# Attention PSUM banks dealt anew: pairwise maxima, one exponential per head, TensorE work in pieces

## The edit

Banks 0 and 1 hold scores, one bank per head; banks 2 to 5 hold maxima, two pairs of heads. VectorE takes the maxima of a pair in one instruction over two banks; ScalarE takes one exponential per head. TensorE waits, ahead of each phase, for the exponential of two phases earlier, and ahead of each pair for the maximum of two pairs earlier. The products with the values and the transposes of the context are issued in halves, the products between the two phases of a pair. Four waits of SyncE on st_ready ahead of the first loads of a stage are gone; counts of the semaphores follow.

```diff
-        self.st_ready = g.shared_sem("core_st_ready", 8 * nb)
-        self.exp_done = g.shared_sem("core_exp_done", 8 * nb)
-        self.mx_ready = g.shared_sem("core_mx_ready", H * nb)
-        self.mx_done = g.shared_sem("core_mx_done", H * nb)
+        self.st_ready = g.shared_sem("core_st_ready", H * nb)
+        self.exp_done = g.shared_sem("core_exp_done", H * nb)
+        self.mx_ready = g.shared_sem("core_mx_ready", 8 * nb)
+        self.mx_done = g.shared_sem("core_mx_done", 8 * nb)
...
-            return nc.tensor.matmul(g.bank[4 + a][:, first:first + kw], g.Q6[b.buf][rows, u, qt * P:(qt + 1) * P],
+            return nc.tensor.matmul(g.bank[2 + 2 * (u % 2) + a][:, first:first + kw], g.Q6[b.buf][rows, u, qt * P:(qt + 1) * P],
...
-            return nc.tensor.matmul(g.bank[2 * (u % 2) + a][:, self.offset[kt]:self.offset[kt] + n],
+            return nc.tensor.matmul(g.bank[a][:, self.offset[kt]:self.offset[kt] + n],
...
         def phase(bm, be, u, a):
 
-            if bm:
-                after(pe, self.mx_done, H * bm.no + 2 * u + a - 1)
+            if bm and a == 0:
+                after(pe, self.mx_done, 8 * bm.no + u - 1)
+            if be:
+                after(pe, self.exp_done, H * be.no + 2 * u + a - 1)
             for i in range(nqt):
                 start = self.bias is None or i == 0
                 if bm:
@@ -439,24 +441,21 @@
                 if be:
                     st = scores(be, u, 1 - a, i, start)
             if bm and self.bias is not None:
-                mx = add_bias(bm, g.bank[4 + a], False)
+                mx = add_bias(bm, g.bank[2 + 2 * (u % 2) + a], False)
             if be and self.bias is not None:
-                st = add_bias(be, g.bank[2 * (u % 2) + 1 - a], True)
-            if bm:
+                st = add_bias(be, g.bank[1 - a], True)
+            if bm and a == 1:
                 mx.then_inc(self.mx_ready.sem, 1)
-            if be and a == 1:
+            if be:
                 st.then_inc(self.st_ready.sem, 1)
 
-        def heads(bm, be, u):
+        def begin(bm, be, u):
 
             if bm and u == 0:
                 pe.wait_ge(*self.feat[bm.buf].at(bm.feat))
             if be:
                 if u % 4 == 0:
                     pe.wait_ge(*self.m_in[be.buf][u // 4].at((be.use + 1) * 32))
-                after(pe, self.exp_done, be.no * 8 + u - 1)
-            phase(bm, be, u, 0)
-            phase(bm, be, u, 1)
 
...
-        def values(b, grp):
-
-
-            if grp == 0:
-                pe.wait_ge(*self.va_ready.at(b.no + 1))
-            pe.wait_ge(*self.exp_done.at(b.no * 8 + 2 * grp + 2))
-            after(pe, self.ot_done, b.no * 4 + grp)
-            for kt in range(nqt):
-                lo, n = self.queries[kt]
-                for hh in range(4):
-                    last = nc.tensor.matmul(
-                        g.bank[6][PVW * hh:PVW * hh + PVW, lo:lo + n],
-                        g.VA[b.par][:, kt, 8 * (hh % 2) + 2 * grp + hh // 2, :],
-                        g.PT[grp % 2][:, hh, self.offset[kt]:self.offset[kt] + n],
-                        start=kt == 0, stop=kt == nqt - 1)
-            last.then_inc(self.pv_done.sem, 1)
-
-        def turn_context(b, qt):
-
-            after(pe, self.mts_done, self.m_turned)
-            after(pe, self.cx_done, self.turned)
-            pe.wait_ge(*self.ot_done.at(b.no * 4 + 4))
-            for grp in range(4):
+        def values(b, grp, kt):
+
+
+            if kt == 0:
+                if grp == 0:
+                    pe.wait_ge(*self.va_ready.at(b.no + 1))
+                pe.wait_ge(*self.exp_done.at(b.no * H + 4 * grp + 4))
+                after(pe, self.ot_done, b.no * 4 + grp)
+            lo, n = self.queries[kt]
+            for hh in range(4):
+                last = nc.tensor.matmul(
+                    g.bank[6][PVW * hh:PVW * hh + PVW, lo:lo + n],
+                    g.VA[b.par][:, kt, 8 * (hh % 2) + 2 * grp + hh // 2, :],
+                    g.PT[grp % 2][:, hh, self.offset[kt]:self.offset[kt] + n],
+                    start=kt == 0, stop=kt == nqt - 1)
+            if kt == nqt - 1:
+                last.then_inc(self.pv_done.sem, 1)
+
+        def turn_context(b, qt, half):
+
+            if half == 0:
+                after(pe, self.mts_done, self.m_turned)
+                after(pe, self.cx_done, self.turned)
+                pe.wait_ge(*self.ot_done.at(b.no * 4 + 4))
+            for grp in (2 * half, 2 * half + 1):
                 last = nc.tensor.transpose(g.bank[7][:, grp * P:(grp + 1) * P], g.OT[b.par][:, grp, qt * P:(qt + 1) * P],
                                            g.ident[:, :])
-            last.then_inc(self.cxt_ready.sem, 1)
-            self.turned += 1
+            if half == 1:
+                last.then_inc(self.cxt_ready.sem, 1)
+                self.turned += 1
 
         self.m_turned = self.turned = 0
 
         def step(j, bm, be, bc):
             for u in range(8):
-                heads(bm, be, u)
-                if u == 1:
-                    if be:
-                        after(pe, self.mts_done, self.m_turned)
-                        turn_m(be, 1)
-                    if bc:
-                        values(bc, 3)
-                elif u % 2 == 1 and be:
-                    values(be, u // 2 - 1)
+                begin(bm, be, u)
+                phase(bm, be, u, 0)
+                if be and u >= 2 and u % 2 < nqt:
+                    values(be, u // 2 - 1, u % 2)
+                if bc and u < nqt:
+                    values(bc, 3, u)
+                phase(bm, be, u, 1)
+                if be and u == 1:
+                    after(pe, self.mts_done, self.m_turned)
+                    turn_m(be, 1)
                 if bm and u == 5:
                     after(pe, self.mts_done, self.m_turned)
                     turn_m(bm, 0)
-                if bc and u % 4 == 3 and u // 4 < nqt:
-                    turn_context(bc, u // 4)
+                if bc and u % 4 >= 2 and u // 4 < nqt:
+                    turn_context(bc, u // 4, u % 2)
...
-                        act.wait_ge(*self.st_ready.at(be.no * 8 + u + 1))
                         if u % 2 == 0:
                             after(act, self.pv_done, be.no * 4 + grp - 1)
-                        nc.scalar.activation(g.PT[grp % 2][:, 2 * (u % 2):2 * (u % 2) + 2, 0:self.width],
-                                             g.bank2[u % 2][:, :, 0:self.width], ACT.Exp, scale=SCALE)\
-                          .then_inc(self.exp_done.sem, 1)
+                        for n, a in enumerate((1, 0)):
+                            act.wait_ge(*self.st_ready.at(be.no * H + 2 * u + n + 1))
+                            nc.scalar.activation(g.PT[grp % 2][:, 2 * (u % 2) + a, 0:self.width],
+                                                 g.bank[a][:, 0:self.width], ACT.Exp, scale=SCALE)\
+                              .then_inc(self.exp_done.sem, 1)
...
-            for a in range(2):
-                dve.wait_ge(*self.mx_ready.at(H * b.no + 2 * u + a + 1))
-                nc.vector.tensor_reduce(g.MS[:, 0:n, a, u], g.bank[4 + a][:, 0:n * w].rearrange("p (n k) -> p n k", n=n),
-                                        axis=AX_X, op=ALU.max, negate=True).then_inc(self.mx_done.sem, 1)
+            dve.wait_ge(*self.mx_ready.at(8 * b.no + u + 1))
+            nc.vector.tensor_reduce(g.MS[:, 0:n, :, u].rearrange("p n a -> p a n"),
+                                    g.bank2[1 + u % 2][:, :, 0:n * w].rearrange("p a (n k) -> p a n k", n=n),
+                                    axis=AX_X, op=ALU.max, negate=True).then_inc(self.mx_done.sem, 1)
 
...
-        self.bank2 = [PS[:, 2 * i:2 * i + 2, :] for i in range(2)]
+        self.bank2 = [PS[:, 2 * i:2 * i + 2, :] for i in range(3)]
...
-                sp.wait_ge(*core_a0.st_ready.at(8 * B))
```

More of the change, by code:

```diff
@@ L571, in maxima @@
             n, w = self.mx_blocks, P if self.causal else nqt * P
-            for a in range(2):
-                dve.wait_ge(*self.mx_ready.at(H * b.no + 2 * u + a + 1))
-                nc.vector.tensor_reduce(g.MS[:, 0:n, a, u], g.bank[4 + a][:, 0:n * w].rearrange("p (n k) -> p n k", n=n),
-                                        axis=AX_X, op=ALU.max, negate=True).then_inc(self.mx_done.sem, 1)
+            dve.wait_ge(*self.mx_ready.at(8 * b.no + u + 1))
+            nc.vector.tensor_reduce(g.MS[:, 0:n, :, u].rearrange("p n a -> p a n"),
+                                    g.bank2[1 + u % 2][:, :, 0:n * w].rearrange("p a (n k) -> p a n k", n=n),
+                                    axis=AX_X, op=ALU.max, negate=True).then_inc(self.mx_done.sem, 1)
         def join(b, half):
             four = slice(4 * half, 4 * half + 4)
-            dve.wait_ge(*self.mx_done.at(H * b.no + 8 * half + 8))
+            dve.wait_ge(*self.mx_done.at(8 * b.no + 4 * half + 4))
             nc.vector.tensor_tensor(g.MS[:, 1, :, four], g.MS[:, 1, :, four], g.MS[:, 2, :, four], ALU.min)\
@@ L634, in parts_of_m @@
             else:
```

(17 more changed lines are left out.)

## What the kernel has to compute

```python
# x: (8, 256, 128); 16 heads of 8 columns
x = _layernorm(x + _L0_attn_ref(x, ...))            # rotary attention      (core_a0)
x = _layernorm(x + _L0_xattn_ref(x, ctx, ctx))      # causal ALiBi          (core_x0)
x = _layernorm(x + _L0_ffn_ref(x, ...))             # a fraction of tokens  (core_f0)
x = _layernorm(x + _L1_attn_ref(x, ...))            # attention, own bias   (core_a1)
x = _layernorm(x + _L1_xattn_ref(ctx, ctx, x, mask, ...))  # masked         (core_x1)
x = _layernorm(x + _L1_ffn_ref(x, ...))             # experts, top 2 of 8
# each attention:
scores = jnp.einsum('bhqd,bhkd->bhqk', q, k) / jnp.sqrt(Dh)
attn = jax.nn.softmax(scores, axis=-1)
out = jnp.einsum('bhqk,bhkd->bhqd', attn, v)
```

## Where the time went without the edit

| What | Value |
|---|---|
| Median of 3 runs | 1119.14 us (1118.9 to 1121.42) |
| The profiled execution's own time | 1122.17 us |
| Its span in the profile | 1120.4 us |
| Mean granted TensorE clock, share of full | 0.821 |
| TensorE busy | 826.8 us (74%) |
| VectorE busy | 628.3 us (56%) |
| ScalarE busy | 520.2 us (46%) |
| GpSimd busy | 182.7 us (16%) |
| First to last row maximum (line 574) | 63.0 to 884.2 us |

### Its profile

One profiled execution on the slowest core, in us unless ns is written; L12 is line 12 of the kernel. 1 busy time (PEld: TensorE's weight loads), 2 busy tenths in 40 slices (PEclk: granted clock), 3 DMA queues, 4 the chain that ended last, 5 costly groups with the idle time before them and its releaser, 6 DMA issues.

```text
span 1120.4 us, 20492 instructions
## 1 busy us (share of the span) xinstructions
PE 826.8 (74%) x7236; PEld 458.8 (41%) x7237; DVE 628.3 (56%) x1590; ACT 520.2 (46%) x867; POOL 182.7 (16%) x312
## 2 busy tenths in 40 slices
PE   6167777389997636965847777479999972999970
PEld 3013334324443322434513334313333342999970
DVE  3277774366774733326257774446666435455567
ACT  2237776425555321323617776405555531566640
POOL 3421110101110020000501110120000006503214
PEclk9659999569999775557758999759999975999995
DMA  5842204342101023000522210152120051212212
GB/s 160 236 121 59 57 14 152 99 108 59 53 10 71 15 71 72 4 1 1 170 57 64 64 34 2 35 119 63 31 57 4 2 221 44 79 47 65 66 40 70
DMA packets 75656, 75.56 MB, mean 67 GB/s; under 512 B 21472, under 2 KB 65248, under 8 KB 74800
## 3 DMA queue, kind: packets, MB, share of 16 engines
q1 hardware_dynamic: 72400, 64.10, 20.7%
q0 software_dynamic: 3168, 10.29, 2.7%
HBM read 50.66 MB, written 23.13 MB: 66 GB/s over the span
## 4 chain that ended last, share of the span: by engine, by line
PE 62%; DVE 14%; issue 6%; SPq 5%; DMA 5%; POOL 4%; ACT 4%; POOLq 0%; DVEq 0%; ACTq 0%
PE PS L413 13%; PE PS L429 12%; PE PS L480 12%; PE PS L1611 7%; DVE MS L574 7%; PE PS L493 4%; PE PS L1621 4%; SPq L666 3%; PE PS L420 2%; DMA rows_q<-parts 2%; PE PS L173 1%; PE PS L827 1%; POOL experts_x L1522 1%; ACT X L858 1%; POOL parts L300 1%
## 5 line engine op out<-in xcount | busy, mean ns | idle before, releaser
L574 DVE TENSOR_REDUCE MS<-PS 128x2 f32<-128x512 f32 (+2 forms) x576 | 341.2, 615 | 164.8 <-PE PS L429 120.9
L550 ACT ACTIVATE BIG<-PS 128x1024 f32<-128x1024 f32 (+2 forms) x288 | 260.1, 907 | 218.2 <-PE PS L429 156.7
L413 PE MATMUL PS<-BIG 62*128 62x256 bf16 (+1 forms) x1088 | 218.0, 289 | 131.7 <-DVE MS L574 56.8
L420 PE MATMUL PS<-BIG 64*128 64x256 bf16 (+1 forms) x1088 | 199.8, 276 | 0.4 <-DMA BIG<-MT 0.4
L413 PEld LDWEIGHTS PS<-BIG 62*128 62x128 bf16 x1088 | 70.5, 97 | 282.3 <-issue 190.3
L480 PE MATMUL PS<-BIG,VA 128*32 128x256 f32 (+1 forms) x2176 | 144.9, 380 | 3.5 <-ACT OT L529 3.5
L1611 PE MATMUL PS<-OT,VA 128*128 128x128 f32 x736 | 96.4, 278 | 0.4 <-ACT OT L1668 0.4
L1611 PEld LDWEIGHTS PS<-OT,VA 128*128 128x128 f32 x736 | 91.1, 195 | 0.7 <-ACT OT L1668 0.7
L480 PEld LDWEIGHTS PS<-BIG,VA 128*32 128x32 f32 x2176 | 62.6, 112 | 51.3 <-issue 30.0
L639 POOL CAST MB<-MS 128x16 bf16<-128x16 f32 (+1 forms) x72 | 14.2, 197 | 416.6 <-DVE MS L574 326.0
L589 DVE RECIPROCAL rsum<-PS 128x16 f32<-128x16 f32 x68 | 17.5, 257 | 110.7 <-PE PS L493 110.7
(11 more groups left out here) (218 smaller groups left out, 1093.7 us busy)
## 6 DMA issues: line engine op xcount, KB each, us to landing
rows_q<-parts SPq DMA_DIRECT2D x32, 192.0 KB, 2.4
rows_k<-parts SPq DMA_DIRECT2D x32, 192.0 KB, 2.1
BIG<-rows_q SPq DMA_DIRECT2D x64, 96.0 KB
BIG<-rows_k SPq DMA_DIRECT2D x64, 96.0 KB
BIG<-in_ex_w SPq DMA_DIRECT2D x3, 2048.0 KB, 11.8
BIG<-rows_q SPq DMA_DIRECT2D x64, 64.0 KB
BIG<-rows_k SPq DMA_DIRECT2D x64, 64.0 KB
OT<-experts_x SPq DMA_DIRECT2D x46, 64.0 KB
```

Of the source, the lines that this page charges most:

```text
L413: return nc.tensor.matmul(g.bank[4 + a][:, first:first + kw], g.Q6[b.buf][rows, u, qt * P:(qt + 1) * P], g.K6[b.buf][rows, u, 0:kw], start ...
L420: return nc.tensor.matmul(g.bank[2 * (u % 2) + a][:, self.offset[kt]:self.offset[kt] + n], g.K6[b.buf][rows, u, kt * P:(kt + 1) * P], g.Q6 ...
L550: nc.scalar.activation(g.PT[grp % 2][:, 2 * (u % 2):2 * (u % 2) + 2, 0:self.width], g.bank2[u % 2][:, :, 0:self.width], ACT.Exp, scale=SCALE)\
L574: nc.vector.tensor_reduce(g.MS[:, 0:n, a, u], g.bank[4 + a][:, 0:n * w].rearrange("p (n k) -> p n k", n=n), axis=AX_X, op=ALU.max, negate= ...
```

## On the chip

The kernel now needs 1.9% more time.

The changed kernel takes 1141.1 us (median of 8 runs, 1139.7 to 1142.15) beside 1119.37 us of the kernel before in the same runs: a ratio of 1.0191, 95% interval 1.0175 to 1.0208, so 21.7 us slower. Its profiled execution took 1141.3 us, span 1139.4 us; its mean granted TensorE clock, 0.834 of full against 0.821 before, was not lower, so the clock does not explain the loss.

A forecast was written before the change was run, and what follows sets the result against it. VectorE was taken to bound the attentions without a bias and TensorE those with one. 19 us gained minus 5 us lost made 14 us gained, so 1105 us, range 1090 to 1123.

The forecast's parts named there:

- VectorE sets the pace in the attentions without a bias: Unbiased attentions: VectorE takes 1.75 us per pair, 1.37 us of it maxima; one paired maximum of 1.18 us saves 0.19 us.
- Two exponentials of about 585 ns: ScalarE, unbiased attentions: 1.17 us per pair instead of 1.02, some 1.35 with half an evacuation, under the 1.56 VectorE would leave.
- A gain of 0.15 us per pair: Two unbiased stages of 64 pairs each: the cheaper maximum, less a tight exponential-to-scores loop, gains 19 us.
- In the stages with a bias TensorE is the limit: Biased stages: ScalarE and VectorE wait for TensorE's bias matmul, 39.8 and 15.9 us, so a cheaper maximum brings nothing.
- values that now wait for the exponential just before them: Biased stages: this wait and more changes between kinds of matmul may cost 0.04 us per pair, 5 us over 128 pairs.
- The strongest way to the other side: TensorE waits for almost every exponential: unbiased stages keep 1.75 us, biased lose 0.1 per pair, about 1132 us; slower's chance 0.14.

## Review

### Why the kernel became slower and the prediction was wrong

The main cause: the products with the values come in groups (four heads, two pairs) that share one bank. The change issues a group in two halves and moved the first half one and a half pairs of heads earlier on TensorE, the second half a pair earlier, but left ScalarE's copy that frees their bank (the evacuation) where it was, behind the exponentials of the pair before. TensorE sat idle 44.9 us ahead of the products for that copy, and the scores behind them came late. With that copy alone moved ahead, in front of the second exponential of that pair, the kernel took 1107.68 us instead of 1141.1, and was 1.04% faster than the one before (interval 0.73 to 1.34%). With the products and transposes put back whole in their old place, and the new banks kept, it took 1120.68 us beside 1120.53 of the kernel before: the new banks, with the removed waits of SyncE, changed nothing in all that can be measured. With the products and transposes in pieces on the old banks it took 1195.55 us.

Point by point:

- VectorE sets the pace in the attentions without a bias, and one maximum per pair takes its load down: right. The paired maximum took 1223 ns (forecast about 1180), so VectorE's bound fell by 0.15 us per pair and not by 0.19, and TensorE's wait for it, 14.8 us in 70 us ahead of the matmuls for the maxima, vanished. With the new banks alone core_a0, the first stage without a bias, went from 14.07 to 13.29 us per item (8 pairs), 0.10 us per pair.
- Two exponentials of about 585 ns: right, 597 ns.
- A gain of 0.15 us per pair, 19 us in the two stages without a bias: this step failed: at 14.03 instead of 14.07 us per item core_a0 gained next to nothing. The forecast counted the evacuation as half of 365 ns of ScalarE's busy time per pair, and the products' wait for it as nothing. It is also a link in a chain of waits: products wait for it, it waits for the last exponential, and that for scores which stand behind earlier products. In 70 us of core_a0 that wait was 10.3 us. With the copy moved ahead, 0.1 to 0.2 us per pair were gained (12.3 to 13.3 us per item), about as forecast.
- In the stages with a bias TensorE is the limit, and values that now wait for the exponential just before them may cost 0.04 us per pair, 5 us in all: this step failed too, by the same wait. The limit was rightly named, so a wait put into TensorE's order there is time lost. The cost was 0.15 us per pair in core_x0 (15.79 less 14.59, by 8 pairs) and 0.14 in core_x1 (20.27 less 19.15). The forecast had the wait for the exponential, but put the wait for the evacuation behind it at nothing. In core_x0 the copy made up 1.26 us per item (15.79 less 14.53), more than the whole loss of 1.20. In core_x1 it made up 0.62 of the 1.12 (20.27 less 19.65); what else the pieces bring stands for 0.32 (19.65 less 19.33 with the new banks and whole products) and the banks for 0.18 (19.33 less 19.15).
- The strongest way to the other side is the two score banks, which would keep the unbiased stages at 1.75 us per pair and cost the biased ones 0.1, 1132 us in all: the direction came true, but by another mechanism, and that 1132 us lay nearer than the forecast is luck. With the new banks alone a pair of core_a0 took 1.66 us, and core_x0 and core_x1 lost 0.03 and 0.02 us per pair. The new banks do cost in the last item of core_a0, 18.11 us with the banks alone instead of 14.45, which the gain of the other items paid back. This loss was not foreseen.

The sum forecast 19 minus 5 us gained and came out at 21.7 us lost. That the kernel with the copy moved ahead took 1107.68 us, near the forecast 1105, is luck in part: the first item of core_a0 came out 3.6 us earlier than before and its last took 2.85 us longer, and neither was forecast. Not settled: core_a1 began 9.4 us earlier after core_f0 in the changed trace (117.1 to 107.7 us from the last product to the first item's last; the four other variants stand at 112.8 to 114.1); the faster fill seen in core_a0, 3.8 us, may account for part of it. What the removed waits of SyncE do was not tried alone, nor was the price of the products' remaining waits for exponentials and for GpSimd's copy of the values.

### What to carry to other kernels

When work is moved ahead on one engine, list every semaphore that it waits for, and for each look up where the instruction that raises it stands in its own engine's order; slack of 1.9 us in the old trace shows up in no idle time as long as it is there. A buffer's release must be moved along with its next use: here that one copy decided between 2% slower and 1% faster. Where an engine works in order and is the limit, a wait stands in front of all that follows, not only in front of the instruction that has it.

### What the runs showed of the hardware

Small groups of matmuls cost more than their share here. In core_a0 of the changed kernel, half a group of products, 8 matmuls, held TensorE 0.56 or 0.57 us to the weights of the next scores (118.34 to 118.90, then 119.92 to 120.49), 1.13 us for both. In the kernel before a whole group of 16 went from 122.61 to 123.61 and from 126.46 to 127.35, 1.00 and 0.89 us to the transposes behind it, as its timeline shows:

```profile
123.61 0.66 PE L493 MATMUL PS<-ident,OT 128*128 128x128 f32 x4
...
126.46 1.07 PE L480 MATMUL PS<-BIG,VA 128*32 128x256 f32 x16
127.35 0.28 PE L466 MATMUL PS<-ident_bf,MB 128*16 128x128 bf16 x2
```

By these rows the halves took 0.13 to 0.24 us more per group, but what follows them is not alike. A whole group with scores right behind it and two small transposes among its products went from 119.45 to 120.51 in the kernel before, 1.06 us, only 0.07 us less than the two halves. The Trainium skill, TensorEngine Tiling (Array Packing), section Key Properties, says that a change of tiling mode drains TensorE; products of 128 rows beside scores of 62 and 64 rows are such a change. The trace fits this, as the changed kernel has one such change more per group and the halves took longer, but no run sets the price of the change apart.

One paired maximum saved 145 ns (twice 684 less 1223), and two exponentials of half the size cost 170 ns (twice 597 less 1024).
